# Local attention on one core: VectorE takes the sums of squares ahead of the output's normalisation and the maxima

## The chip, the cores and the metric

The kernel runs on one core of one Trainium2 chip. Times are device microseconds (us) of the whole program, and the median of the runs counts. One profiled execution of the kernel gives the rows below. Engines: PE is TensorE (matmuls and transposes), DVE is VectorE, ACT is ScalarE, POOL is GpSimd, SP issues the DMAs.

## The reference, cut to what matters

The program is a macaron block over x of shape (2, 2048, 256): half a local-attention transformer, a causal attention, and half a local-attention transformer again. The local-attention transformer has two layers, so a layer runs four times in all. The attention of one layer is, in short:

```
h = shift_token(x);  q, k, v = split(h @ wqkv, 3)          # 8 heads of 64
q = q / max(|q|, 1e-12) * qs;  k = k / max(|k|, 1e-12) * ksc
q, k = rotary_xpos(q, k)
o = softmax(mask(8 * q @ [k_before, k]^T)) @ [v_before, v]   # windows of 128 tokens
x = x + o @ wo
```

A multilayer perceptron follows in each layer; the change does not touch it. Everything is float32.

## The kernel before, in words

Each engine runs its own written-out program, and semaphores join them. In `local` (one per engine) the 4096 tokens of a layer are 32 windows of 128 tokens, and a step s works on three windows at once: the projections of window s (parts under `if a`), the scores of window s-1 (`if bc`), the values and the output projection of window s-2 (`if de`). There are 34 steps in a layer: 4 written out, 28 in a loop that unrolls 4, and 2 at the end without a new window. So steps 2 to 31 have all three parts.

The order of an engine within a step is the order of the lines.

- PE: `project` (L710, q, k and v of window s), `turn_p` (L723, the probabilities of s-2 transposed), `turn_qk` (L732, q and then k of s-1 transposed; waits for `k_scaled`, and for k also for VectorE's first copy of probabilities, `pt_dve`), `turn_r` (L740), `values` (L753), `scores` (L769), `project_out` (L776; waits for `o_normed`).
- ACT: the raw q and k (L1110), two copies of turned probabilities (L1114), the turned q (L1117), the wide reciprocals (L1122), the squares of q and k of window s (L1126, `sq_done`), v (L1128), then the eight exponentials of s-1 (L1134, `p_done`), which wait for the negated maxima (`negm`).
- DVE: the reciprocal of the sums of s-2 (L1368) and its widening (L1373), the rotation of q (L1358, L1359), two copies of turned probabilities (L1379), the turned k (L1382), the rotation of k (L1358, L1359), the output's normalisation (L1388, `o_normed`), in every fourth step a copy of the mask (L1393), the masked scores with their maxima (L1408) and the negated maxima (L1413), the sums of squares (L1417) and their clamp (L1422, both `ss_done`), the addition of the output to x (L1426).
- POOL: the sum of the two halves of the rotation, q and k together (L1702, once `rot_done` says that both rotations are done), the inverse square root of the clamped sums (L1706, waits for the clamp), k times it (L1710, `k_scaled`), the staging of a later window's input (L1692).

The clamp and POOL's two operations next to it read:

```
nc.vector.tensor_scalar(SSc, SS, 1e-24, None, ALU.max).then_inc(ss_done, 1)
...
gt(QK, T1, T2, ALU.add).then_inc(qk_sum, 1)
pool.wait_ge(ss_done, W(2, s, 2))
...
gt(RN[:, r % 2, :], SSc, half_neg[:, :], ALU.pow).then_inc(rn_done, 1)
```

Every operand of these lies in SBUF. The normalisation (L1388) and the maxima (L1408) read one operand from PSUM. No DMA is issued inside a step.

Of the kernel before, what the change touches and what calls it, by code (L numbers as in the profile page):

```python
# [12 lines left out]
ALU = mybir.AluOpType  # L13
ACT = mybir.ActivationFunctionType
AX = mybir.AxisListType
# [6 lines left out]
LH, LD = 8, 64  # L22
# [67 lines left out]
def macaron(nc, x, W_dq, W_uq, W_dkv, W_uk, W_uv, W_o, wqkv, q_scale, k_scale, wo, ln_g, ln_b, w1, b1, w2, b2,  # L90
            tables, constants, out, resid, stages=None):
    ds = bass.ds
    with ExitStack() as ctx:
        def sem(name):
            return ctx.enter_context(nc.semaphore(name))
# [48 lines left out]
        SQ = cut.take(2 * INNER)  # L144
# [7 lines left out]
        SS = cut.take(16)  # L152
        SSc = cut.take(16)
# [103 lines left out]
        sq_done = sem("sq_done")  # L257
        v_saved = sem("v_saved")
        ss_done = sem("ss_done")
        rn_done = sem("rn_done")  # L260
# [229 lines left out]
        def wait_alone(eng, s, value):  # L490


            eng.wait_ge(s, value)
            eng.sem_inc(carrier, 1)
# [13 lines left out]
        def tok(t):  # L508

            return t * P + t // WPB  # L510
# [19 lines left out]
        def score_bank(hd):  # L530

            g, h = hd // 2, hd % 2
            return 3 + 2 * (g // 2) + h, (g % 2) * 2 * P
# [762 lines left out]
        def _(dve):  # L1296
# [46 lines left out]
            def local(p):  # L1343
                def W(k, t, i):
                    return (p * NT + t) * k + i

                tab4 = tab.rearrange("p (w n) -> p w n", w=WPB)

                def rotate(t, r, c, first):
                    dve.wait_ge(qk_raw, W(2, t, c + 1))  # L1350
                    if not first:
                        dve.wait_ge(qk_sum, W(1, t - 1, 1))
                    w = t % WPB
                    raw = QR[:, c * INNER:(c + 1) * INNER]
                    cs = tab4[:, ds(w, 1), 2 * c * LD:(2 * c + 1) * LD].to_broadcast([P, LH, LD])
                    sn = tab[:, ds(w * (4 * LD) + (2 * c + 1) * LD, LD)]
                    sl = slice(c * INNER, (c + 1) * INNER)
                    tt(T1[:, sl].rearrange("p (h n) -> p h n", h=LH), raw.rearrange("p (h n) -> p h n", h=LH), cs, ALU.mult).then_inc(rot_done, 1)  # L1358
                    tt(T2[:, sl].rearrange("p (h s n) -> p h s n", h=LH, s=2),  # L1359
                       raw.rearrange("p (h s n) -> p h s n", h=LH, s=2)[:, :, ::-1, :],  # L1360
                       sn.rearrange("p (s n) -> p s n", s=2).unsqueeze(1).to_broadcast([P, LH, 2, LD // 2]),
                       ALU.mult).then_inc(rot_done, 1)

                def step(s, r, a, bc, de, t0=None):
                    t2, t1 = s - 2, s - 1
                    if de:
                        dve.wait_ge(p_done, W(8, t2, 8))
                        nc.vector.reciprocal(RS, SUM).then_inc(recip, 1)  # L1368
                        dve.wait_ge(recip, W(1, t2, 1))
                        if t0 != 2:  # L1370
                            dve.wait_ge(r_ready, W(1, t2 - 1, 1))

                        cp(RX.rearrange("p (h n) -> p h n", h=LH), RS.unsqueeze(2).to_broadcast([P, LH, LD])).then_inc(r_wide, 1)  # L1373
                    if a:
                        rotate(s, r, 0, t0 == 0)
                    if de:
                        for g in (1, 3):
                            dve.wait_ge(p_turned, W(4, t2, g + 1))
                            cp(PT[:, g, :], banks[:, P_BANK[g], :]).then_inc(pt_dve, 1)  # L1379
                    if bc:  # L1380
                        dve.wait_ge(qk_turned, W(2, t1, 2))
                        cp(KT[:, (r + 3) % 2, :, :], banks[:, K_BANK, :].rearrange("p (g n) -> p g n", g=4)).then_inc(k_saved, 1)  # L1382
                    if a:
                        rotate(s, r, 1, t0 == 0)
                    if de:
                        dve.wait_ge(r_kept, W(1, t2, 1))
                        dve.wait_ge(o_ready, W(1, t2, 1))
                        tt(OT.rearrange("p k n -> p (k n)"), banks[:, 7, :], RT, ALU.mult).then_inc(o_normed, 1)  # L1388
                    if bc:
                        if r == 1 and t0 is None:  # L1390

                            off = C_FIRST - (C_FIRST - C_EVEN) * ((t1 % WPB + WPB - 1) // WPB)
                            cp(MC, const[:, ds(off, 2 * P)]).then_inc(mask_set, 1)  # L1393
                            dve.wait_ge(mask_set, p * (NT // 4 - 1) + t1 // 4)
                        if r % 2 == 0:
                            mask = const[:, C_ODD:C_ODD + 2 * P]
                        elif r == 1 and t0 is None:
                            mask = MC
                        elif r == 1 and t1 % WPB == 0:
                            mask = const[:, C_FIRST:C_FIRST + 2 * P]  # L1400
                        else:
                            mask = const[:, C_EVEN:C_EVEN + 2 * P]
                        dve.wait_ge(rn_done, W(1, t1, 1))
                        for q in range(2):
                            wait_alone(dve, s_ready, W(2, t1, q + 1))
                            for hd in range(4 * q, 4 * q + 4):
                                at, c0 = score_bank(hd)
                                nc.vector.tensor_tensor_reduce(  # L1408
                                    out=S[:, hd, :], in0=banks[:, at, c0:c0 + 2 * P], in1=mask, scale=1.0,
                                    scalar=-3e38, op0=ALU.add, op1=ALU.max, accum_out=MX[:, hd:hd + 1]).then_inc(s_max, 1)  # L1410
                            half = slice(4 * q, 4 * q + 4)
                            dve.wait_ge(s_max, W(8, t1, 4 * q + 4))
                            nc.vector.scalar_tensor_tensor(out=NMX[:, half], in0=MX[:, half], scalar=-1.0, in1=RN[:, (r + 3) % 2, half],  # L1413
                                                           op0=ALU.mult, op1=ALU.mult).then_inc(negm, 1)
                    if a:
                        dve.wait_ge(sq_done, W(1, s, 1))
                        nc.vector.reduce_sum(SS, SQ.rearrange("p (h n) -> p h n", n=LD), AX.X).then_inc(ss_done, 1)  # L1417
                        dve.wait_ge(ss_done, W(2, s, 1))
                        if t0 != 0:
                            dve.wait_ge(rn_done, W(1, s - 1, 1))  # L1420

                        nc.vector.tensor_scalar(SSc, SS, 1e-24, None, ALU.max).then_inc(ss_done, 1)  # L1422
                    if de:
                        dve.wait_ge(wo_ready, W(1, t2, 1))
                        c = ds(tok(t2) + 1, P)
                        tt(XB[:, :, c], banks[:, 7, 0:2 * P].rearrange("p (k n) -> p k n", k=KD), XA[:, :, c], ALU.add)\  # L1426
                            .then_inc(x_added, 1)

                dve.wait_ge(attn_w, p * 16 * 9 + 16 * 9)
                tt(tab.rearrange("p (w n) -> p w n", w=WPB), tab.rearrange("p (w n) -> p w n", w=WPB),  # L1430
                   gains.rearrange("p s d -> p (s d)").unsqueeze(1).to_broadcast([P, WPB, 4 * LD]), ALU.mult).then_inc(tab_ready, 1)
                dve.wait_ge(tab_ready, p * 3 + 3)
                for s in range(4):
                    step(s, s, True, s >= 1, s >= 2, s)
                with dve.Fori(1, NT // 4) as q4:
                    i = 4 * q4
                    for r in range(4):
                        step(i + r, r, True, True, True)
                step(NT, 0, False, True, True)
                step(NT + 1, 1, False, False, True)  # L1440

# [364 lines left out]
```

## Time and profile before

| what | value |
|---|---|
| median of 3 runs | 4771.14 us (4769.06 to 4781.41) |
| profiled execution, its own time | 4769.1 us |
| its span | 4767.3 us |
| PE busy | 4195.4 us (88%) |
| DVE busy | 2967.1 us (62%) |
| ACT busy | 2385.0 us (50%) |
| POOL busy | 1055.1 us (22%) |
| mean granted TensorE clock | 0.952 |

Busy shares are means over the whole program. The four layers' local attentions are stretches of about 480 us each; the rows below are from them. In rows of the timeline an instruction's own time can overlap that of the next on its engine by some hundredths of a us, as engines are pipelined.

### The profile page before, as it was taken

The numbers are of one execution on the slowest core, as the hardware profiler recorded it, in microseconds if no ns is written. First come the engines' busy times: TensorE is split into PE (matmuls) and PEld (weight loads), VectorE is DVE, ScalarE is ACT, GpSimd is POOL, SyncE is SP. The second block draws the span as 40 slices with busy tenths as digits, with TensorE's granted clock in tenths as the row PEclk, the third lists the DMA queues.
The fourth block names the chain that finished last, engine by engine and source line by source line (L and its number), as shares of the span: only waits on it lengthen the run. The fifth ranks groups of instructions, "written<-read, shape, count | busy, mean of one in ns | idle before, by whom it ended". The sixth has DMA issues, their size and how long they took to land. (4 is left out here: it accounts for less than half of the span.)

```text
span 4767.3 us, 80249 instructions
## 1 busy us (share of the span) xinstructions
PE 4195.4 (88%) x26208; PEld 2682.9 (56%) x26208; DVE 2967.1 (62%) x6720; ACT 2385.0 (50%) x4665; POOL 1055.1 (22%) x763
## 2 busy tenths in 40 slices
PE   6999899899989668888888888888999898999897
PEld 4777577577667433333333333335776676777676
DVE  3777644777744456765665765626777445777544
ACT  2666533566633123455455455555666334666432
POOL 2454300455400100000000000004544002554100
PEclk8999999999999867999999999999999899999898
DMA  3000100000000100000000000020000100000002
GB/s 124 1 0 0 39 4 0 13 0 0 0 6 0 38 2 3 2 3 2 3 3 2 3 3 2 2 84 1 0 0 0 43 0 13 0 0 0 6 0 71
DMA packets 39180, 56.78 MB, mean 12 GB/s; under 512 B 16904, under 2 KB 31920, under 8 KB 38192
## 3 DMA queue, kind: packets, MB, share of 16 engines
q1 hardware_dynamic: 38960, 53.99, 3.3%
q8 instruction: 121, 1.98, 0.2%
q14 instruction: 99, 0.81, 0.1%
HBM read 39.81 MB, written 12.59 MB: 11 GB/s over the span
## 5 line engine op out<-in xcount | busy, mean ns | idle before, releaser
L1593 DVE TENSOR_REDUCE arena<-banks 128x1 f32<-128x512 f32 (+3 forms) x1280 | 721.5, 607 | 198.4 <-PE banks L960 93.0
L1134 ACT ACTIVATE local_space<-local_space 128x256 f32<-128x256 f32 x1024 | 600.3, 589 | 400.1 <-DVE local_space L1413 400.1
L1261 ACT ACTIVATE arena<-banks 128x1024 f32<-128x1024 f32 (+3 forms) x640 | 561.1, 895 | 468.3 <-PE banks L1006 253.8
L710 PE MATMUL banks<-layer_space,local_space 128*128 128x512 f32 x1536 | 690.2, 599 | 33.0 <-DVE layer_space L1430 19.9
L957 PE MATMUL banks<-arena 96*128 96x512 bf16 (+3 forms) x1280 | 464.7, 380 | 123.8 <-DVE arena L1593 109.2
L1706 POOL TENSOR_TENSOR local_space<-local_space,half_neg 128x16 f32<-128x16 f32 x128 | 374.9, 2929 | 534.8 <-ACT local_space L1134 521.6
L710 PEld LDWEIGHTS banks<-layer_space,local_space 128*128 128x128 f32 x1536 | 285.4, 193 | 350.8 <-issue 337.1
L957 PEld LDWEIGHTS banks<-arena 96*128 96x128 bf16 x1280 | 122.1, 99 | 513.1 <-DVE arena L1593 470.4
L1702 POOL TENSOR_TENSOR local_space<-local_space 128x1024 f32<-128x1024 f32 x128 | 301.5, 2355 | 396.4 <-DVE local_space L1359 396.4
L1472 DVE SCALAR_TENSOR_TENSOR mlp_space<-banks,layer_space,mlp_space 114x512 f32<-114x512 f32 (+1 forms) x192 | 144.1, 751 | 360.0 <-PE banks L846 202.1
L1006 PE MATMUL banks<-arena 108*128 108x512 bf16 (+3 forms) x1280 | 356.4, 355 | 8.9 <-DMA arena<-arena 7.3
L846 PE MATMUL banks<-hn_hi,w_hi 128*128 (+1 forms) x768 | 321.1, 418 | 0.0
L1408 DVE CUSTOM_DVE_ANT_0 local_space<-banks,const 128x256 f32<-128x256 f32 x800 | 291.6, 421 | 46.0 <-PE banks L769 43.7
L1773 POOL COPY arena<-XA 128x512 f32 (+1 forms) x32 | 34.4, 1076 | 1262.9 <-DVE arena L1572 1238.5
L1021 PE MATMUL banks<-arena 128*32 128x512 f32 (+3 forms) x2560 | 310.5, 558 | 0.0
L846 PE MATMUL banks<-hn_lo,w_hi 128*128 (+1 forms) x768 | 305.6, 398 | 0.0
L846 PE MATMUL banks<-hn_hi,w_lo 128*128 (+1 forms) x768 | 304.1, 396 | 0.0
L723 PEld LDWEIGHTS banks<-const,local_space 128*128 128x128 f32 x2048 | 231.0, 141 | 85.9 <-issue 69.8
L776 PE MATMUL banks<-local_space,layer_space 128*128 128x128 f32 x2048 | 262.6, 281 | 3.5 <-DVE local_space L1388 3.5
L723 PE MATMUL banks<-const,local_space 128*128 128x128 f32 x2048 | 250.6, 274 | 15.5 <-ACT local_space L1134 15.5
L776 PEld LDWEIGHTS banks<-local_space,layer_space 128*128 128x128 f32 x2048 | 238.2, 191 | 45.5 <-issue 41.1
L769 PE MATMUL banks<-local_space 64*128 64x256 f32 x2048 | 257.5, 391 | 3.5 <-DVE local_space L1382 3.5
(150 smaller groups left out, 7519.6 us busy)
## 6 DMA issues: line engine op xcount, KB each, us to landing
resid<-XB SPq DMA_DIRECT2D x2, 4098.0 KB, 12.4
layer_space<-in_tables SPq DMA_DIRECT2D x4, 2048.0 KB, 15.9
layer_space<-in_L_ffn_wqkv SPq DMA_DIRECT2D x4, 1536.0 KB, 13.9
XB<-resid SPq DMA_DIRECT2D x12, 512.0 KB, 7.5
layer_space<-in_L_ffn_w SPq DMA_DIRECT2D x4, 1364.0 KB
arena<-in_L_attn_x SPq DMA_DIRECT2D x8, 512.0 KB, 5.0
out<-arena SPq DMA_DIRECT2D x8, 512.0 KB, 3.0
XB<-resid SPq DMA_DIRECT2D x4, 513.0 KB, 5.7
```

The lines of the kernel that those rows point to most:

```text
L710: last = mm(banks[:, c, :], hT[:, r % 2, k, :], wqkv_sb[:, k, c * INNER:(c + 1) * INNER], start=(k == 0), stop=(k == 1))
L723: last = nc.tensor.transpose(banks[:, P_BANK[g], c:c + P], S[:, 2 * g + h, s * P:(s + 1) * P], ident)
L776: last = mm(banks[:, 7, c * P:(c + 1) * P], wo_sb[:, k, c * P:(c + 1) * P], OT[:, k, :], start=(k == 0), stop=(k == 3))
L846: last = mm(banks[:, 2 + 2 * s + c % 2, :], w[:, k, a:a + P], h[:, hk], start=(i == 0), stop=(i == 5))
L957: last = mm(bank[:, 0:w], QT[par][0:KS, h, (4 * qb + r) * P:(4 * qb + r + 1) * P], KTc[par][0:KS, h, kc * BLK:kc * BLK + w], start=True, s ...
L1006: last = mm(bank[:, 0:w], KTc[par][0:KS + MROWS, hd, kt * P:(kt + 1) * P], QT[par][0:KS + MROWS, hd, qb * BLK + j * P:(qb + 1) * BLK], sta ...
L1021: last = mm(banks[32 * h:32 * h + VW, 6, j * P:BLK], VS[par][:, kt, h, :], PR[:, t % 2, h, 0:w], start=(kt == 0), stop=(kt == 4 * qb + 3))
L1134: nc.scalar.activation(S[:, h, :], S[:, h, :], ACT.Exp, bias=NMX[:, h:h + 1], scale=RN[:, rn, h:h + 1], accum_out=SUM[:, h:h + 1]).then_in ...
L1261: nc.scalar.activation(PR[:, t % 2, 2 * hp:2 * hp + 2, 0:w], banks[:, 2 * hp:2 * hp + 2, 0:w], ACT.Exp, scale=CSCALE).then_inc(e_done, 1)
L1593: nc.vector.reduce_max(MXP[:, r * HG + h, kc:kc + 1], banks[:, 4 + i % 2, 0:w], AX.X).then_inc(s1_max, 1)
L1702: gt(QK, T1, T2, ALU.add).then_inc(qk_sum, 1)
L1706: gt(RN[:, r % 2, :], SSc, half_neg[:, :], ALU.pow).then_inc(rn_done, 1)
```

## The change: one block of VectorE's step is moved up

In DVE's step the wait for the squares, the sums (L1417) and the clamp (L1422) come right behind the rotation of k, ahead of the normalisation (L1388) and of the maxima (L1408, L1413), in place of behind them. No instruction is added or taken away, and the other engines' programs are the same.

```
                     if a:
                         rotate(s, r, 1, t0 == 0)
+                        dve.wait_ge(sq_done, W(1, s, 1))
+                        nc.vector.reduce_sum(SS, SQ.rearrange("p (h n) -> p h n", n=LD), AX.X).then_inc(ss_done, 1)
+                        dve.wait_ge(ss_done, W(2, s, 1))
+                        if t0 != 0:
+                            dve.wait_ge(rn_done, W(1, s - 1, 1))
+
+                        nc.vector.tensor_scalar(SSc, SS, 1e-24, None, ALU.max).then_inc(ss_done, 1)
                     if de:
                         dve.wait_ge(r_kept, W(1, t2, 1))
                         dve.wait_ge(o_ready, W(1, t2, 1))
...
-                    if a:
-                        dve.wait_ge(sq_done, W(1, s, 1))
-                        nc.vector.reduce_sum(SS, SQ.rearrange("p (h n) -> p h n", n=LD), AX.X).then_inc(ss_done, 1)
-                        dve.wait_ge(ss_done, W(2, s, 1))
-                        if t0 != 0:
-                            dve.wait_ge(rn_done, W(1, s - 1, 1))
-
-                        nc.vector.tensor_scalar(SSc, SS, 1e-24, None, ALU.max).then_inc(ss_done, 1)
                     if de:
                         dve.wait_ge(wo_ready, W(1, t2, 1))
```

## Rows read from the trace of the kernel before

**Rows 1.** Busy us by engine (count) of two stretches; then granted clock, DMA share, GB/s

```profile
100.00:150.00 50.00, 44.84 (x289) 30.22 (x289) 36.58 (x97) 29.65 (x75) 28.40 (x20) 1.00 0.00 1
200.00:250.00 50.00, 48.66 (x338) 34.29 (x337) 38.80 (x103) 33.36 (x88) 26.19 (x17) 1.00 0.00 0
```

**Rows 2.** Timeline of one step, PE: start us, duration us, instruction, [idle before]

```profile
236.07 1.09 PE L732 MATMUL banks<-const,local_space 128*128 128x128 f32 x8 [1.12 <-POOL local_space L1710]
...
241.35 2.05 PE L776 MATMUL banks<-local_space,layer_space 128*128 128x128 f32 x16
...
250.28 1.09 PE L732 MATMUL banks<-const,local_space 128*128 128x128 f32 x8
```

**Rows 3.** What PE's turning of q and k waited for: total us, times, longest

```profile
PE banks L732 <- POOL local_space L1710: 51.4, 39, 2.1
...
PE banks L732 <- DVE local_space L1379: 7.1, 31, 0.4
```

**Rows 4.** Timeline of the same step, the other engines

```profile
238.12 1.02 ACT L1126 ACTIVATE local_space<-banks 128x1024 f32<-128x1024 f32 x1
238.40 0.68 DVE L1359 TENSOR_TENSOR local_space<-local_space,layer_space 128x512 f32<-128x512 f32 x1
...
239.17 2.35 POOL L1702 TENSOR_TENSOR local_space<-local_space 128x1024 f32<-128x1024 f32 x1 [2.76 <-DVE local_space L1359]
...
239.61 0.69 DVE L1388 TENSOR_TENSOR local_space<-banks,local_space 128x512 f32<-128x512 f32 x1 [0.52 <-PE banks L753]
240.75 0.42 DVE L1408 CUSTOM_DVE_ANT_0 local_space<-banks,const 128x256 f32<-128x256 f32 x1 [0.45 <-PE banks L769]
...
242.45 0.60 ACT L1134 ACTIVATE local_space<-local_space 128x256 f32<-128x256 f32 x1 [2.81 <-DVE local_space L1413]
...
245.61 2.91 POOL L1706 TENSOR_TENSOR local_space<-local_space,half_neg 128x16 f32<-128x16 f32 x1 [4.09 <-ACT local_space L1134]
...
247.26 0.20 DVE L1368 RECIPROCAL local_space<-local_space 128x8 f32<-128x8 f32 x1 [1.21 <-ACT local_space L1134]
...
248.56 0.69 DVE L1359 TENSOR_TENSOR local_space<-local_space,layer_space 128x512 f32<-128x512 f32 x1
248.60 1.55 POOL L1710 TENSOR_TENSOR local_space<-local_space 128x512 f32<-128x512 f32 x1
```

**Rows 5.** Timeline of a layer's last step, normalisation and output projection

```profile
571.74 0.69 DVE L1388 TENSOR_TENSOR local_space<-banks,local_space 128x512 f32<-128x512 f32 x1 [1.79 <-PE banks L753]
572.48 2.05 PE L776 MATMUL banks<-local_space,layer_space 128*128 128x128 f32 x16 [0.86 <-DVE local_space L1388]
```

**Rows 6.** All instances of the clamp's line: duration ns min/median/max, first and last start

```profile
L1422 DVE TENSOR_SCALAR local_space<-local_space x128: 174/175/1304, 100.4 to 4445.3; 128x16 f32<-128x16 f32 x128
```

**Rows 7.** Timeline of a layer's first step, DVE and POOL

```profile
99.13 1.22 DVE L1417 TENSOR_REDUCE local_space<-local_space 128x16 f32<-128x1024 f32 x1
99.30 2.35 POOL L1702 TENSOR_TENSOR local_space<-local_space 128x1024 f32<-128x1024 f32 x1 [7.13 <-DVE local_space L1359]
100.38 1.30 DVE L1422 TENSOR_SCALAR local_space<-local_space 128x16 f32<-128x16 f32 x1
...
101.75 0.69 DVE L1358 TENSOR_TENSOR local_space<-local_space,layer_space 128x512 f32<-128x512 f32 x1
101.76 3.46 POOL L1706 TENSOR_TENSOR local_space<-local_space,half_neg 128x16 f32<-128x16 f32 x1
102.36 0.71 DVE L1359 TENSOR_TENSOR local_space<-local_space,layer_space 128x512 f32<-128x512 f32 x1
```

**Rows 8.** Timeline of a layer's third step (step 2): reciprocal and turning of q, k

```profile
116.73 0.20 DVE L1368 RECIPROCAL local_space<-local_space 128x8 f32<-128x8 f32 x1 [1.92 <-ACT local_space L1134]
...
119.06 0.65 PE L732 MATMUL banks<-const,local_space 128*128 128x128 f32 x4 [1.60 <-POOL local_space L1710]
...
120.13 0.66 PE L732 MATMUL banks<-const,local_space 128*128 128x128 f32 x4 [0.42 <-DVE local_space L1379]
```

**Rows 9.** All instances of the mask's copy: duration ns min/median/max, first and last start

```profile
L1393 DVE COPY local_space<-const x28: 1452/1454/1460, 166.6 to 4410.7; 128x256 f32 x28
```

## The prediction

> **What bounds the kernel now.** I read the busy time by stretch first, then PE's waits, then the timeline of one step on all engines, and last the places where the moved instructions meet other company than usual.
>
> Inside a layer's local attention PE is busy 48.66 of 50 us at a granted clock of 1.00, the 2.4 GHz level [rows 1], so PE's order of work is the path. One step, from one turning of q and k to the next, is 250.28 - 236.07 = 14.21 us without a gap [rows 2]. The other engines matter only where PE waits for them. Over all four layers its turning of q and k waited 51.4 us for POOL's scaling of k, 39 times, and 7.1 us for VectorE's copy of probabilities, 31 times [rows 3]. The wait for POOL is what the change can win: k's scaling waits for the inverse square root, and that for the clamp, which VectorE does last in its step; POOL's root starts only at 245.61 although POOL's sum had ended at 241.52 [rows 4].
>
> The second thing to see is the slack that the move spends. The normalisation starts at 239.61 [rows 4]. From its start to the projection that needs it, where PE does wait for it, are 572.48 - 571.74 = 0.74 us [rows 5]. So its result is there at 240.35, and the output projection starts at 241.35 [rows 2]: 1.00 us to spare.
>
> **The change part by part.** No instruction is added; the moved ones and those behind them are taken one by one.
>
> *The sums* (1.22 us) now start when k is rotated (238.40 + 0.68 = 239.08) and the squares are done (238.12 + 1.02 = 239.14) [rows 4]. With a hand-over of about 0.06 they run from 239.20 to 240.42.
>
> *The clamp* takes 175 ns in the median, but 1304 ns at the longest [rows 6], and the long one shows what will happen. In the first step of a layer there is no normalisation and there are no maxima, so VectorE does there exactly what it will now do in every step: rotation of k, sums, clamp. POOL's sum of the rotation's halves starts at 99.30, the clamp comes to its turn at 100.38 and ends at 101.68, just behind the end of POOL's sum at 101.65, and VectorE's next instruction starts at 101.75 [rows 7]. The clamp did not run until POOL was done. VectorE's sums, under the same POOL instruction, took their usual 1.22, and POOL's sum its usual 2.35. In a steady step POOL's sum starts at 239.17, released by the rotation of k itself [rows 4], so it always runs when the clamp comes. From its start to VectorE's next instruction I take the 101.75 - 99.30 = 2.45 us of [rows 7].
>
> *The normalisation* thus starts at 239.17 + 2.45 = 241.62 at the earliest, and PE's output projection at 241.62 + 0.74 = 242.36 in place of 241.35: PE waits 1.01 us in a step. It could be up to 0.18 more, if two waits of the normalisation cost 0.09 each, which is the hand-over from the rotation's end (239.08) to POOL's start (239.17) [rows 4]. So 1.01 to 1.19; I take 1.05, near the lower end, since both semaphores have long been raised by then. The steps that have both a new window and a normalisation are steps 2 to 31, 30 in each of 4 layers: 120 x 1.05 = 126 us (121 to 143).
>
> *The maxima* start behind the normalisation, at 241.62 + 0.69 = 242.31 to about 242.5, in place of 240.75. What is late next: the exponentials start 1.70 after the maxima (242.45 - 240.75), the reciprocal 4.81 after the first exponential (247.26 - 242.45), and the rotation of q ends 1.91 after the reciprocal's start (248.56 + 0.61 - 247.26) [rows 4]; then comes the copy of probabilities that the turning of k needs, 0.69 by the copies of the same size. That ends at 251.4 to 251.6. PE, 1.01 to 1.05 late, reaches the turning of q at 242.4 + (250.28 - 241.35) = 251.3 and that of k half of 1.09 later, at 251.86 [rows 2]. So the late maxima are still covered, by 0.3 to 0.5 us. In every fourth step the mask's copy lies ahead of the maxima and may eat this; I leave the 7.1 us of [rows 3] where they are and put up to 0.35 more into the range, for 28 steps 0 to 10 us.
>
> *The early clamp.* POOL's root starts at 241.63, ends at 244.54, and k is scaled (1.55) at 246.1 [rows 4], 5 us ahead of the turning. All waits for it go, but two kinds. The first of a layer, 2.1 us [rows 3], turns window 0, where nothing is moved: 4 x 2.1 = 8.4 stay. In step 2 the wait of 1.60 [rows 8] is replaced by another: step 1 has no normalisation, its maxima come right behind the rotation today and 2.3 us later then (2.45 less a hand-over). So the reciprocal of step 2 goes from 116.73 to 119.0, the copy of probabilities ends 1.91 + 0.69 later at 121.6, and the turning of k starts there and not at 120.13 [rows 8]: 1.5 us later in each layer, 6 us in all. What comes back is 51.4 - 8.4 - 4 x 1.6 = 36.6 us.
>
> The clock needs no term. In the stretch from 100 to 150 PE was busy only 44.84 of 50 us and was still granted 1.00 [rows 1]; with the new wait it would be busy 14.21 of 15.26 us, 46.5 of 50.
>
> **Sum.** 126 + 6 - 36.6 = +95 us. On the profiled execution's own 4769.1 us (2 us under the median of the runs) this gives 4864, and with those 2 us 4866 us for a median. The kernel's runs tell about 0.3% (14 us) from no change.
>
> **The rivals.**
>
> *The clamp isn't held up, and the early root wins.* Everywhere outside the first step it takes 175 ns [rows 6]. Then it ends at 240.42 + 0.2 = 240.6, the projection waits for 240.6 to 240.8 + 0.74 = 241.35 to 241.55, so 0 to 0.2 us, 0 to 24 us in all, against 36.6 won: on the mean of 12 about -25 us, 4746 us, faster. It decides at the point where POOL's sum is over when the clamp comes: that would have to be 1.1 us shorter than its 2.35 (241.52 against 240.42). Against it: in [rows 7] the two instructions are the same, of the same shapes, in the same order.
>
> *The sums are held up as well.* In [rows 7] they start 0.17 ahead of POOL's sum; in a steady step they start some 0.03 behind it (239.20 against 239.17), and no row shows that case. If POOL then kept them off until 241.6, all of their 1.22 and the clamp's 0.2 would come on top: 120 x 1.4 = 168 us more, 5034 us. Against it: POOL's sum was not lengthened by the sums that ran under it, so they take nothing that it needs.
>
> *POOL's root holds up VectorE too.* The root now runs from 241.63 to 244.54, under the mask's copy and the negated maxima, where today it runs under neither. If it kept off, for its whole time, those VectorE instructions that read and write only SBUF, the first negated maxima would be ready about 0.65 late (244.6 in place of 243.9 to 244.0). The copy of probabilities then ends some 0.35 behind the turning of k, in 92 steps 32 us. In the 28 steps with a mask's copy, the copy would end at 244.67 in place of about 242.5, and the turning be some 2.1 late: 59 us. Together 4957 us. For it: the mask's copy takes 1452 to 1460 ns in all 28 instances [rows 9], so VectorE's copies do get held up. Against it: in [rows 7] the root was itself put off by 0.55 by VectorE's rotation, and the rotation's next instruction (102.36, 0.71) then ran at its usual length within the root's time. So the root, with 16 elements to read, holds the way only for a moment.
> The Trainium skill ("SBUF — State Buffer", section "Who interferes with whom") says that VectorE and GpSimd share one pair of ports as an exclusive lock, and that whichever starts first has it for the whole instruction. Taken for the root's whole recorded span, that would be this rival; the 0.71 us instruction of [rows 7] disagrees.
>
> **How the numbers follow.** Clamp held up, all else as summed: 0.75. Root holds VectorE too: 0.08. Sums held up too: 0.05. Clamp free: 0.08. A mixture near today's time: 0.04. The forecast is the first, 4866; its own range goes from 4850 (the lower end of the wait, and the late copies hidden) to about 4900 (1.19 and the mask's steps). The whole range reaches a little further both ways, to 4835 and 4935, which leaves out the clear cases of the other three. Faster by over 0.3%: 0.08 (clamp free). Within 0.3%: 0.04. Slower by over 0.3%: 0.88.
>
> **What would show it.** In the changed kernel's profile the clamp's line should have a median near 1.1 to 1.3 us in place of 0.175, ending with POOL's sum in every step; the output projection should wait for the normalisation about 1 us in 120 steps; PE's waits for the scaling of k should fall from 39 to 4, and POOL's root should start right behind its sum. The sums should stay at 1.22. The step should be about 15.3 us in all four phases of the loop. If the clamp stays at 0.175, the first rival is right; if the sums grow beyond 1.3, the second; if the mask's copy ends with the root or the negated maxima grow beyond 0.3, the third. A wait of PE in turning the probabilities would be one that I did not see.

## The result, and the profile after

The changed kernel takes 4824.75 us in the median (4816.18 to 4829.01), beside 4772.23 us for the kernel before on the same chip: a ratio of 1.0105, 95% interval 1.0083 to 1.0126. It is slower, as forecast, but by about 52 us where 95 were forecast, and the time lies below the range's lower end of 4835. The profiled execution took 4828.5 us, 59 more than that of before. Of this some 48 lie in the four layers' local attentions, 10 to 13 in each (479 to 482 us before, 491 to 492 after, from the first rotation to the last addition to x); the rest lies in parts that the change does not touch.

First comes the same stretch as in [rows 1], then PE's waits that answer to [rows 3], with the new one ahead (total us, times, longest).

```profile
200.00:250.00 50.00, 46.65 (x345) 34.01 (x342) 40.59 (x113) 29.72 (x77) 24.98 (x18) 1.00 0.00 0
```

```profile
PE banks L776 <- DVE local_space L1395: 98.0, 123, 0.9
...
PE banks L732 <- POOL local_space L1709: 8.2, 4, 2.1
...
PE banks L732 <- ACT local_space L1114: 3.1, 4, 0.8
...
PE banks L732 <- DVE local_space L1379: 0.4, 1, 0.4
```

PE now waits for the normalisation (L1395) about 0.8 us in nearly every step. Its 39 waits for POOL have shrunk to the 4 at the heads of the layers. The granted clock stays at 1.00 although PE is busy only 46.65 of 50.

The next rows show one step on PE (answers to [rows 2]; L723 is the turning of the probabilities, L732 of q and k, L776 the output projection), and the other engines around it (to [rows 4]), from the timeline.

```profile
239.05 1.91 PE L723 MATMUL banks<-const,local_space 128*128 128x128 f32 x16
...
240.79 1.39 PE L732 MATMUL banks<-const,local_space 128*128 128x128 f32 x8
...
243.43 0.69 DVE L1359 TENSOR_TENSOR local_space<-local_space,layer_space 128x512 f32<-128x512 f32 x1
...
244.19 2.36 POOL L1701 TENSOR_TENSOR local_space<-local_space 128x1024 f32<-128x1024 f32 x1 [8.16 <-DVE local_space L1359]
244.20 1.22 DVE L1386 TENSOR_REDUCE local_space<-local_space 128x16 f32<-128x1024 f32 x1
...
245.45 1.13 DVE L1391 TENSOR_SCALAR local_space<-local_space 128x16 f32<-128x16 f32 x1
246.50 0.68 DVE L1395 TENSOR_TENSOR local_space<-banks,local_space 128x512 f32<-128x512 f32 x1
246.75 2.91 POOL L1705 TENSOR_TENSOR local_space<-local_space,half_neg 128x16 f32<-128x16 f32 x1 [0.20 <-DVE local_space L1391]
...
247.23 2.05 PE L776 MATMUL banks<-local_space,layer_space 128*128 128x128 f32 x16 [0.79 <-DVE local_space L1395]
...
248.58 0.16 DVE L1420 SCALAR_TENSOR_TENSOR local_space<-local_space 128x4 f32<-128x4 f32 x1
...
249.74 1.04 POOL L1709 TENSOR_TENSOR local_space<-local_space 128x512 f32<-128x512 f32 x1
...
250.25 0.55 DVE L1420 SCALAR_TENSOR_TENSOR local_space<-local_space 128x4 f32<-128x4 f32 x1
...
254.27 1.91 PE L723 MATMUL banks<-const,local_space 128*128 128x128 f32 x16
```

Read it from the clamp (L1391): it comes to its turn at 245.45 and ends at 246.58, just behind POOL's sum (244.19 + 2.36 = 246.55). The same holds for all 128 clamps in the trace: each ends 0.03 to 0.04 us behind POOL's sum. The normalisation starts at 246.50, 2.31 us behind the start of POOL's sum, and 0.73 later the projection that waited for it. POOL's root starts at 246.75, right behind its sum, and k is scaled at 250.78, 5.2 us ahead of the turning of q and k at 256.02.

Below are all instances of the sums, the clamp and the mask's copy (duration ns min/median/max), which answer to [rows 6, 9].

```profile
L1386 DVE TENSOR_REDUCE local_space<-local_space x128: 1210/1220/1223, 99.9 to 4501.4; 128x16 f32<-128x1024 f32 x128
```

```profile
L1391 DVE TENSOR_SCALAR local_space<-local_space x128: 710/1122/1302, 101.2 to 4502.6; 128x16 f32<-128x16 f32 x128
```

```profile
L1400 DVE COPY local_space<-const x28: 275/276/279, 171.9 to 4474.2; 128x256 f32 x28
```

The clamp went from 175 to 1122 ns in the median. The sums kept their 1220, though they now start under POOL's sum. The mask's copy fell from 1454 to 276 ns: it used to stand behind POOL's sum itself, and the root that now runs over it, in all 28 instances, does not hold it.

Where the 52 us come from shows when four steps, one turn of the loop, are cut at PE's three instructions (before from 204.36, after from 209.19; sums of four, us):

| stretch of PE's step | before | after | difference |
|---|---|---|---|
| turning of probabilities to turning of q and k | 1.74 + 1.90 + 3.04 + 1.89 = 8.57 | 1.74 + 1.74 + 1.74 + 1.75 = 6.97 | -1.60 |
| turning of q and k to output projection | 5.66 + 5.28 + 5.28 + 5.28 = 21.50 | 6.21 + 6.09 + 6.44 + 6.07 = 24.81 | +3.31 |
| output projection to turning of probabilities | 28.18 | 28.16 | -0.02 |
| sum | 58.25 | 59.94 | +1.69 |

Times 30 (120 steps) that is +99 - 48 = +51 us. Summed over all 124 steps of the two traces in which PE turns probabilities, the three lines are -47, +96 and +2 us, which is again +51.

The first line holds something that no list of waits shows. These are two of the steps of before in which the turning of q and k starts with no wait recorded, and POOL's scaling of k ahead of the recorded wait of [rows 2]:

```profile
218.81 1.91 PE L723 MATMUL banks<-const,local_space 128*128 128x128 f32 x16
220.71 1.09 PE L732 MATMUL banks<-const,local_space 128*128 128x128 f32 x8
...
234.38 1.56 POOL L1710 TENSOR_TENSOR local_space<-local_space 128x512 f32<-128x512 f32 x1
...
262.61 1.91 PE L723 MATMUL banks<-const,local_space 128*128 128x128 f32 x16
264.35 0.60 PE L732 MATMUL banks<-const,local_space 128*128 128x128 f32 x4
```

In the first the turning follows after 1.90 us, in the second, where POOL had scaled k early, after 1.74. The 0.16 us between them are a wait as well, as the runs below bear out. The rows say so themselves: where the wait of 1.12 is recorded, the turning starts at 236.07, 0.13 behind the scaling's end (234.38 + 1.56 = 235.94); where none is recorded, in [rows 2, 4], it starts at 250.28, and the scaling ends at 248.60 + 1.55 = 250.15, again 0.13 ahead. The wait is not listed because PE's turning of probabilities is recorded for 1.91 us, while its successor can start after 1.74: the first 0.17 us of a wait lie under that overlap, which is more than the hundredths of other rows. For the same reason each listed wait there is about 0.17 short: the table has 3.04 - 1.74 = 1.30 where 1.12 is listed.

### The profile page after: what moved, and what is told of

Its sections match the earlier page's. It is cut to its first block and busy times, and to the rows that moved or that the text cites. A ratio compares the mean times of both kernels' runs of the same rounds, so it can differ in the third digit from the quotient of the medians.

```text
span 4826.7 us, 80249 instructions
## 1 busy us (share of the span) xinstructions
PE 4190.8 (87%) x26208; PEld 2681.0 (56%) x26208; DVE 3036.2 (63%) x6720; ACT 2385.0 (49%) x4665; POOL 994.2 (21%) x763
## 5 line engine op out<-in xcount | busy, mean ns | idle before, releaser
L776 PE MATMUL banks<-local_space,layer_space 128*128 128x128 f32 x2048 | 262.6, 281 | 98.2 <-DVE local_space L1395 98.0
L776 PEld LDWEIGHTS banks<-local_space,layer_space 128*128 128x128 f32 x2048 | 238.2, 191 | 148.7 <-DVE local_space L1395 147.3
L723 PEld LDWEIGHTS banks<-const,local_space 128*128 128x128 f32 x2048 | 232.7, 142 | 92.9 <-issue 72.1
L723 PE MATMUL banks<-const,local_space 128*128 128x128 f32 x2048 | 255.6, 276 | 19.7 <-ACT local_space L1134 19.6
```

What stands on the lines that cost most here:

```text
L723: last = nc.tensor.transpose(banks[:, P_BANK[g], c:c + P], S[:, 2 * g + h, s * P:(s + 1) * P], ident)
L776: last = mm(banks[:, 7, c * P:(c + 1) * P], wo_sb[:, k, c * P:(c + 1) * P], OT[:, k, :], start=(k == 0), stop=(k == 3))
```

## The experiments

There were two theories at the outset. *Held clamp*: the clamp cannot run while POOL's sum runs, and everything behind it on VectorE is late for that alone. *Work ahead*: what costs the time is the longer queue ahead of the normalisation, in whatever form.

**The clamp in another form.** The sum's row gets a neighbour that holds 1e-24, and a reduction takes the larger of the two.

```
-        SS = cut.take(16)
+        SS = cut.take(32).rearrange("p (h n) -> p h n", n=2)
...
+                nc.vector.memset(SS[:, :, 1:2], 1e-24).then_inc(tab_ready, 1)
...
-                        nc.vector.reduce_sum(SS, SQ.rearrange("p (h n) -> p h n", n=LD), AX.X).then_inc(ss_done, 1)
+                        nc.vector.reduce_sum(SS[:, :, 0:1], SQ.rearrange("p (h n) -> p h n", n=LD), AX.X).then_inc(ss_done, 1)
...
-                        nc.vector.tensor_scalar(SSc, SS, 1e-24, None, ALU.max).then_inc(ss_done, 1)
+                        nc.vector.tensor_reduce(SSc, SS, AX.X, ALU.max).then_inc(ss_done, 1)
```

> The order of the changed kernel, but the clamp is a maximum over pairs (the sum beside a constant column of 1e-24) by a reduction, where it was a scalar maximum. Theory: the scalar clamp is held up by POOL's sum of the rotation's halves, a reduction is not (the sums of squares ran at 1.22 us under it). Then the clamp's line is at most 0.2 us in every step, the normalisation starts about 1.5 us after POOL's sum has started in place of 2.31, the output projection waits 0 to 0.1 us in place of 0.86, and the early root keeps what it gives back: 4725 to 4735 us, faster than before. Rival: what delays the normalisation is that two instructions with a wait on each other stand ahead of it, whatever form the clamp has: then the projection still waits about 0.8 us and the time stays near 4824.

Measured: 4713.72 us, ratio to the kernel before 0.9867 (0.9851 to 0.9884). From its timeline:

```profile
222.22 2.36 POOL L1702 TENSOR_TENSOR local_space<-local_space 128x1024 f32<-128x1024 f32 x1 [7.15 <-DVE local_space L1359]
222.23 1.22 DVE L1386 TENSOR_REDUCE local_space<-local_space 128x16 f32<-128x1024 f32 x1
...
223.49 0.19 DVE L1391 TENSOR_REDUCE local_space<-local_space 128x16 f32<-128x32 f32 x1
223.59 0.68 DVE L1395 TENSOR_TENSOR local_space<-banks,local_space 128x512 f32<-128x512 f32 x1
...
224.41 2.05 PE L776 MATMUL banks<-local_space,layer_space 128*128 128x128 f32 x16
```

The clamp takes 0.19 us in the middle of POOL's sum, the normalisation starts 1.37 behind the sum's start in place of 2.31, and the projection waits for nothing. All 128 clamps end while POOL's sum still runs. The queue ahead of the normalisation is as long as in the changed kernel; *work ahead* falls. The time is 11 us below what was expected.

The Trainium skill ("SBUF — State Buffer", section "Who interferes with whom") says that a scalar operation can take both read ports, one of which it shares with GpSimd, and that on this chip a reduction never does. This pair of runs agrees: 1122 ns against 186 for the same clamp under the same POOL instruction.

**POOL's sum in halves.** The other side of the same hold: the clamp keeps its form, POOL's instruction becomes short.

```
-                        pool.wait_ge(rot_done, W(4, s, 4))
-                        if t0 != 0:
-                            pool.wait_ge(qk_turned, W(2, s - 1, 2))
-                        gt(QK, T1, T2, ALU.add).then_inc(qk_sum, 1)
+                        for c in range(2):
+                            pool.wait_ge(rot_done, W(4, s, 2 * c + 2))
+                            if t0 != 0:
+                                pool.wait_ge(qk_turned, W(2, s - 1, c + 1))
+                            sl = slice(c * INNER, (c + 1) * INNER)
+                            gt(QK[:, sl], T1[:, sl], T2[:, sl], ALU.add).then_inc(qk_sum, 1)
```

> The changed kernel; POOL adds the rotation's halves of q and of k in two instructions of half the size, q's as soon as q is rotated. Theory: the clamp is held exactly until POOL's sum ends. The half for k starts when the whole sum did and ends about 1.2 us later, before the sums of squares do, so the clamp takes 0.175 us and the projection waits 0 to 0.1 us: 4725 to 4735 us. If the hold were a fixed delay of about 1 us behind any POOL instruction, the clamp would stay near 1.1 us and the time near 4824.

Measured: 4715.5 us, ratio 0.9872 (0.9855 to 0.9888).

```profile
222.17 1.22 DVE L1386 TENSOR_REDUCE local_space<-local_space 128x16 f32<-128x1024 f32 x1
222.31 1.27 POOL L1703 TENSOR_TENSOR local_space<-local_space 128x512 f32<-128x512 f32 x1 [1.23 <-DVE local_space L1359]
...
223.43 0.18 DVE L1391 TENSOR_SCALAR local_space<-local_space 128x16 f32<-128x16 f32 x1
223.53 0.68 DVE L1395 TENSOR_TENSOR local_space<-banks,local_space 128x512 f32<-128x512 f32 x1
...
224.34 2.05 PE L776 MATMUL banks<-local_space,layer_space 128*128 128x128 f32 x16
```

The half for k ends at 223.58, a little behind the sums of squares and not ahead of them as expected; the scalar clamp, at 223.43, takes 0.18 and still ends 0.03 behind POOL, so hardly anything is left to hold. The time is some 10 us below what was expected. With the clamp freed from either side the kernel lands at the same time, about 58 us under the kernel before: the hold costs the changed kernel some 110 us. Held clamp is shown.

**The clamp behind the normalisation.** The clamp's lines go one place down, to right behind L1395.

> The changed kernel, with only the clamp moved back by one place, behind the normalisation and ahead of the maxima. Theory: the sums fit into the slack of the normalisation (1.00 us, and VectorE idled 0.52 of it), and the held clamp now delays only the maxima, by about 0.8 us, which are covered. The projection waits 0, POOL's scaling is never waited for but once a layer: 4715 to 4725 us. Rival: the sums alone use up the slack, and the projection waits 0.2 us or more in each step: 4740 or more.

Measured: 4742.73 us, ratio 0.9932 (0.9917 to 0.9947). The projection waits in no steady step, as expected, but the time is 18 us above the range that was expected. The waits, and the turning of q and k where it is worst:

```profile
PE banks L732 <- DVE local_space L1379: 12.8, 34, 0.4
```

```profile
233.95 1.91 PE L723 MATMUL banks<-const,local_space 128*128 128x128 f32 x16
...
235.69 0.60 PE L732 MATMUL banks<-const,local_space 128*128 128x128 f32 x4
...
236.69 0.66 PE L732 MATMUL banks<-const,local_space 128*128 128x128 f32 x4 [0.39 <-DVE local_space L1379]
```

The second half (k) of the turning is late. From the start of the turning to the projection four steps take 5.52 + 5.43 + 5.85 + 5.33 = 22.13 us.

**Sums and clamp between the two halves of the maxima.** Both move to behind the first negated maxima (q == 0). The first step of a layer has no maxima; there they stay right behind the rotation of k.

> Sums and clamp stand between the two halves of the maxima: behind POOL's sum, behind the normalisation, but 1.6 us earlier than in the kernel before. Theory: the clamp takes 0.175 us, nothing waits for the normalisation, and all of the waits for POOL's scaling go, the hidden ones too: in the kernel before, the turning of q and k starts 1.90 us after the turning of the probabilities where no wait is recorded, and 1.74 us where POOL was early. Here it is 1.74 in all steps: about 4720 us. Rival: the 0.16 us are no wait for POOL: then they stay, the gain is the recorded waits alone, 37 us, and the time 4735 us. The second half of the exponentials may wait 0.5 us for its maxima, which is covered.

Measured: 4754.61 us, ratio 0.9955 (0.9941 to 0.9969). The clamp takes 175 ns, and the turning of q and k follows that of the probabilities after 1.75 us in three of four steps: the 0.16 us were a wait for POOL. But again k is late, and once in four steps q too (2.18 us), and the time is 35 us above the expected 4720:

```profile
PE banks L732 <- DVE local_space L1379: 16.8, 34, 0.5
...
PE banks L732 <- ACT local_space L1114: 10.5, 32, 0.8
```

**The clamp between the two halves of the maxima.** These two misses had one suspected cause: late maxima make late exponentials, and these a late copy of probabilities. Here the sums stay early, and the clamp alone goes behind the first negated maxima.

> Sums early, then the normalisation, the first half of the maxima, the clamp, the second half. It tests why the kernel with the clamp behind the normalisation (4743) and the one with sums and clamp between the maxima (4755) came out slower than the one whose clamp is a reduction (4714), although neither waits at the projection. Theory: they lose it at the turning of k, which waits for VectorE's copy of probabilities, which waits for the exponentials, which waited for late maxima (by 0.5 us for the held clamp; by 1.4 us in the second half for the sums). Here the first maxima are as early as in the fast one and the second half is late by the clamp alone, 0.18 us: the turning of k waits as in the fast one, 4714 to 4722 us. Rival: it is the later root of POOL that costs, and each 0.5 us that the clamp moves back costs; then this one, with the clamp 1 us later than in the 4743 one, is not faster than 4743.

Measured: 4714.79 us, ratio 0.9881 (0.9866 to 0.9897). A root that starts later costs nothing, and 28 us come back against the clamp behind the normalisation. From the turning of q and k to the projection four steps take 5.23 + 5.78 + 5.22 + 5.23 = 21.46, which is 0.67 less than there; times 30 that is 20 of the 28 us. The first maxima start 1.78 us behind the start of POOL's sum here and 2.31 there. So lateness of the maxima by half a microsecond is not free once PE waits for nothing else.

**The normalisation waits for POOL's sum as well.** This tests the forecast's 2.45 us.

```
+                        if a:
+                            dve.wait_ge(qk_sum, W(1, s, 1))
                         tt(OT.rearrange("p k n -> p (k n)"), banks[:, 7, :], RT, ALU.mult).then_inc(o_normed, 1)
```

> The changed kernel with one wait more: the normalisation also waits for the semaphore of POOL's sum. It tests why the forecast took 2.45 us from the start of POOL's sum to VectorE's next instruction where the changed kernel shows 2.31. Theory: the row that the 2.45 came from belongs to a rotation that waits for just this semaphore, so its start was set by POOL's signal and not by the end of the clamp. Then the normalisation here starts 2.45 us behind the sum's start, the projection waits 0.14 to 0.15 us longer in 120 steps, and the time is 17 us above that of the changed kernel, about 4842 us. Rival: the 0.14 us belong to the kind of instruction (two operands in SBUF against one in PSUM); then the wait is raised long enough ahead and the time stays at 4824.

Measured: 4847.92 us, ratio 1.0152 (1.0138 to 1.0166), 23 us above the changed kernel.

```profile
243.91 2.35 POOL L1703 TENSOR_TENSOR local_space<-local_space 128x1024 f32<-128x1024 f32 x1 [8.37 <-DVE local_space L1359]
245.18 1.12 DVE L1391 TENSOR_SCALAR local_space<-local_space 128x16 f32<-128x16 f32 x1
246.40 0.69 DVE L1397 TENSOR_TENSOR local_space<-banks,local_space 128x512 f32<-128x512 f32 x1
```

The normalisation (L1397) starts 2.49 us behind POOL's sum where it was 2.31. An instruction that need not wait for POOL's signal starts a little ahead of the clamp's recorded end; one that must starts 0.10 behind it. The difference, 0.18 in 120 steps, is 22 us, a little more than the 17 expected. The rival, that the 0.14 us belong to the kind of instruction, falls.

**The mask's copy out of the way.** To the kernel with POOL's sum in halves, the copy of the mask moves to the head of VectorE's step, where it waits for the exponentials anyway.

```
                     t2, t1 = s - 2, s - 1
+                    if r == 1 and t0 is None:
+                        off = C_FIRST - (C_FIRST - C_EVEN) * ((t1 % WPB + WPB - 1) // WPB)
+                        cp(MC, const[:, ds(off, 2 * P)]).then_inc(mask_set, 1)
                     if de:
```

> The kernel with POOL's sum in halves (4715), and the copy of the mask, once in four steps, moved from ahead of the maxima to the head of VectorE's step, where VectorE idles 2.5 us for the exponentials. Theory: what is left of waits in the steady steps is the turning of k one step after the mask's copy (1.31 us in place of 1.04 there and 0.05 to 0.1 more around it); with the copy out of the way this goes, 0.3 to 0.5 us in 28 steps: 4700 to 4708 us. Rival: the lateness comes from the normalisation ahead of the maxima and not from the copy; then 4715.

Measured: 4703.14 us, ratio 0.9854 (0.9839 to 0.9870), as expected: with the next run the fastest of all, and below the kernel before and the changed one. The rows show a step and the busy time of a stretch:

```profile
227.31 1.91 PE L723 MATMUL banks<-const,local_space 128*128 128x128 f32 x16
229.06 1.04 PE L732 MATMUL banks<-const,local_space 128*128 128x128 f32 x8
...
234.29 0.94 PE L776 MATMUL banks<-local_space,layer_space 128*128 128x128 f32 x6
```

```profile
200.00:250.00 50.00, 49.92 (x397) 37.87 (x396) 41.18 (x113) 32.39 (x79) 25.70 (x21) 1.00 0.00 0
```

The turning takes 1.04 us in every step from 200 to 290 us, four steps take 14.01 + 14.02 + 14.02 + 14.16 us, and PE is busy 49.92 of 50 us. In these stretches waits seem to have next to nothing more to give; a further gain would have to shorten PE's own work. That is read from the trace and no run tests it.

**All three remedies.**

> The three remedies together: clamp as a reduction over pairs, POOL's sum in halves, the mask's copy at the head of the step. Theory: each of the first two alone frees the normalisation wholly, so together they win nothing more than one; with the mask early 4700 to 4708 us. Rival: each leaves 0.1 us in a step that the other takes: 4690.

Measured: 4704.1 us, ratio 0.9861 (0.9846 to 0.9876), the same as without the other form of the clamp: each of the two remedies for the hold already does all that both do. The rival, 4690 us, falls.

## Why the prediction was wrong in size, step by step

*The bound and the slack* held: PE's order is the path, the normalisation had 1.00 us to spare, and from its start to the projection are 0.73 us (0.74 forecast).

*The sums* start and last as forecast, under POOL's sum too. The rival in which they are held is refuted by 1220 ns in the median and 1223 at most.

*The clamp* is held in every step until POOL's sum ends (128 of 128), as the first step of a layer had told. The rival in which it is free is refuted.

*The normalisation* is the first term that was mis-sized. The forecast read 2.45 us from POOL's sum to VectorE's next instruction off the first step [rows 7], where that next instruction is the rotation of the next window. The rotation waits for `qk_sum`, POOL's signal; the normalisation does not, and starts after 2.31. The added wait gave 2.49 and cost 23 us, which shows it. PE's projection therefore starts 2.31 + 0.73 = 3.04 us behind POOL's sum where it was 241.35 - 239.17 = 2.18 before: 0.86 us late, not 1.01 at the least. In 120 steps that is 103 us where 126 were put down, and below the lower bound of 121. The range rested on that bound, and its upper part went the wrong way: the 0.18 for waits of the normalisation does not occur.

*The early clamp* is the second. The forecast counted the waits that the trace lists and gave back 36.6 us. The table shows 1.60 us in four steps, 48 us: 0.15 to 0.16 in two of four steps is wait that is recorded as none, since PE's instruction appears without a gap, and the wait that is recorded in a third is 0.18 longer than listed. All of it vanishes where POOL is early. The step that the forecast called "without a gap" held such a wait. All listed waits but the first of a layer did go (8.2 us in 4 are left, 8.4 forecast).

*The late maxima* were judged rightly for this kernel, where they are covered by PE's wait at the projection: the turning of k waits 0.35 us in one step of four (1.39 in place of 1.04), where in the kernel before it was about 0.38 (5.66 in place of 5.28). The listed 7.1 us fell to 0.4, but that is the listing and not the wait: the forecast was right to leave it standing. In kernels without that wait they are not covered.

*Step 2 of a layer*: its turning of k was forecast for 121.6 and came at 121.62, but the whole layer had begun 0.8 us later in this execution, so the loss is 0.7 us in a layer and not 1.5: 3 us, not 6.

*The step* was forecast at about 15.3 us in all four phases of the loop. The four are 14.99, 14.87, 15.22 and 14.86.

With the measured sizes the sum is 103 - 48 + 3 = 58 us, less some 4 for the turnings of q and k, which are a little shorter than before (the table's 99 in place of 103), against 52 measured. The wrong bound and the hidden waits each took the forecast the same way, so neither made up for the other.

*The root as a holder* is refuted: the mask's copy takes 276 ns, though the root's 2.91 us run over it, and the first negated maxima, which also lie wholly within the root, keep their 0.16 us (248.58). The forecast's sign for this rival, negated maxima beyond 0.3 us, did show in the second ones, but there POOL's scaling of k held them. The rule of the Trainium skill cited with that rival ("SBUF — State Buffer", "Who interferes with whom"), that the first to start keeps the ports for the whole instruction, fits POOL's sum and its scaling of k, which held the second negated maxima to 0.55 us (249.74 to 250.78 on POOL). It does not fit the root's recorded span, and there the measurement decides; for how much of that span the root holds anything is not shown.

## What to carry to other kernels

Before an instruction of VectorE is moved, look at which GpSimd instruction will run beside it in its new place, and search the trace for one instance where the two already meet; a maximum far above the median in a line's durations points to it. When a duration is read off such an instance, check in the code what else its neighbour waits for. A wait taken off the path can give back more than its listed idle time (here 48 us for 36.6), and it uncovers what it had hidden: here late maxima that cost nothing more behind one wait cost 28 us without it.

## What the runs showed of the hardware that was not expected

A scalar maximum over 16 elements a partition took 1122 ns beside GpSimd's addition, and a maximum by reduction 186 ns. The scalar one ended 0.03 to 0.04 us behind the addition in all 128 cases. GpSimd's addition of 512 elements a partition took 1.27 us and of 1024 2.35. GpSimd's power over 16 elements is recorded for 2.91 us, and VectorE's copy of 256 elements ran in 276 ns within it. Two turnings on TensorE that show no idle time before them differed by 0.16 us in when they started, by whether their input was long ready; the later one started 0.13 us behind the end of GpSimd's instruction, as it did where idle time was recorded.
